# A third set of degree and source tables, and x turned without a copy

## The edit

`oh_lo` and `oh_hi` get three sets instead of two, and DVE fills a set for unit e when PE is done with unit e - 3, no longer e - 2. PE transposes each tile of x straight from `X`; ACT's copy into `xs` goes. To make room, the 32-bit iota of the windows gives way to the bf16 one, the zero tile halves (the store that clears `y_scratch` reads it in rows of 512 bytes where they were 1024), and two small routing tables lie in tables of the layers that are no longer needed; the iota for one of them moves from the start to the hand-over after the second layer.

```diff
+TABS = 3
...
-        oh_lo = sb("oh_lo", [P, 2, 2, 4, P], BF16)
-        oh_hi = sb("oh_hi", [P, 2, 2, 4, NT], BF16)
-        xs = sb("xs", [P, D], F32)
+        oh_lo = sb("oh_lo", [P, TABS, 2, 4, P], BF16)
+        oh_hi = sb("oh_hi", [P, TABS, 2, 4, NT], BF16)
...
-        zero_s = sb("zero_s", [P, D], F32)
+        zero_s = sb("zero_s", [P, D // 2], F32)
...
+        ids_t = idx_t[:, 0:2 * NT].rearrange("p (t k) -> p t k", k=2)
+        vals_t = code_t[:, 0:2 * NT].rearrange("p (t k) -> p t k", k=2)
...
-            pool.iota(iota_w[:, :], pattern=[[1, WIN]], base=0, channel_multiplier=0,
-                      allow_small_or_imprecise_dtypes=True).then_inc(const_set, 1)
...
-            pool.iota(ids_t[:, :, :], pattern=[[P, NT], [N, 2]], base=0, channel_multiplier=1
-                      ).then_inc(const_set, 1)
...
             pool.wait_ge(sums_final, 2)
+            pool.iota(ids_t, pattern=[[P, NT], [N, 2]], base=0, channel_multiplier=1).then_inc(route_const, 1)
...
-            def copy_xs(L, i):
-                wait_count(act, x_turned, NT * L + i)
-                act.activation(xs[:, :], X[:, i, :], ACT.Copy).then_inc(xs_ready, 1)
...
-                    act.dma_start(y_d[2 * P * st:2 * P * (st + 1), :].rearrange("(p r) d -> p r d", p=P),
-                                  zero_s[:, :].unsqueeze(1).to_broadcast([P, 2, D])).then_inc(y_cleared, 16)
+                    act.dma_start(y_d[2 * P * st:2 * P * (st + 1), :].rearrange("(p r) (a d) -> p (r a) d", p=P, a=2),
+                                  zero_s[:, :].unsqueeze(1).to_broadcast([P, 4, D // 2])).then_inc(y_cleared, 16)
...
             def degrees(e):
-                b = e % 2
+                b = e % TABS
...
             def turn_x(L, i):
-                pe.wait_ge(xs_ready, NT * L + i + 1)
+                if L == 0 and i % SEVEN == 0:
+                    pe.wait_ge(x_in[i // SEVEN], 32 if i == NT - SEVEN else 16)
                 wait_count(pe, prep_done, NT * L + i)
                 for c in range(DC):
-                    last = pe.transpose(TB[:, c * P:(c + 1) * P], xs[:, c * P:(c + 1) * P], ident[:, :])
+                    last = pe.transpose(TB[:, c * P:(c + 1) * P], X[:, i, c * P:(c + 1) * P], ident[:, :])
...
+            pe.wait_ge(x1_ready, NT)
             for st in range(ST):
                 step(1, st)
...
                 v.tensor_tensor(onehot[:, st % 2, :, :],
-                                iota_w[:, :].unsqueeze(1).to_broadcast([P, GROUP, WIN]),
+                                iota_lo[:, :].unsqueeze(1).to_broadcast([P, GROUP, WIN]),
...
             def degree_one_hots(e, t):
-                wait_count(dve, hist_done, e - 1)
+                wait_count(dve, hist_done, e - TABS + 1)
...
-                            o[:, e % 2, s, :, :], io[:, :].unsqueeze(1).to_broadcast([P, QUAD, w]),
+                            o[:, e % TABS, s, :, :], io[:, :].unsqueeze(1).to_broadcast([P, QUAD, w]),
...
-                if u < 2:
+                if u < TABS:
                     dve.wait_ge(hist_done, HU)
                 else:
-                    dve.wait_ge(code_done, TD + QUAD * (u - 1))
+                    dve.wait_ge(code_done, TD + QUAD * (u - TABS + 1))
```

More of the change, by code:

```diff
@@ L211, in gnn_kernel @@
         ident = sb("ident", [P, P], F32)
-        iota_w = sb("iota_w", [P, WIN], F32)
         iota_lo = sb("iota_lo", [P, P], BF16)
@@ L224, in gnn_kernel @@
         ones_f = sb("ones_f", [P, P], F32)
-        ids_t = sb("ids_t", [P, NT, 2], I32)
-        vals_t = sb("vals_t", [P, NT, 2], F32)
         blk_n = sb("blk_n", [1, 1], I32)
@@ L381, in gnn_kernel @@
         prep_done = sem("prep_done")
-        xs_ready = sem("xs_ready")
         bias1_in = sem("bias1_in")
@@ L731, in _ @@
             pool.memset(upto, 1.0).then_inc(route_const, 1)
-            pool.wait_ge(route_const, 7)
+            pool.wait_ge(route_const, 8)
             pool.affine_select(out=upper, in_=upper, compare_op=ALU.is_gt, fill=0.0, base=0,
@@ L815, in keep_panels @@
                             n += 1
-            act.wait_ge(x_in[0], 16)
-            copy_xs(0, 0)
             act.wait_ge(fill_set, 2)
@@ L826, in _ @@
                     turned_x(0, st)
[L827 to L830, removed]
                     act.wait_ge(prep_mm, st + 1)
@@ L874, in _ @@
             in_sevens(act, NT, scale_h)
-            copy_xs(1, 0)
             for i in range(NT):
                 turned_x(1, i)
-                if i + 1 < NT:
-                    copy_xs(1, i + 1)
             def stage_sums(tiles):
@@ L980, in _ @@
         def _(pe):
-            pe.wait_ge(const_set, 7)
+            pe.wait_ge(const_set, 6)
             for n, (t, made) in enumerate(((srcF, 1), (srcF, 1), (dstF, 2), (dstF, 2))):
@@ L1062, in build @@
                     (a0, a1), (b0, b1) = HALVES
-                    pe.matmul(BB[0][:, 0:SPAN * (a1 - a0)], oh_lo[:, e % 2, 0, t, :], code[:, SPAN * a0:SPAN * a1],
+                    pe.matmul(BB[0][:, 0:SPAN * (a1 - a0)], oh_lo[:, e % TABS, 0, t, :], code[:, SPAN * a0:SPAN * a1],
                               start=start, stop=stop)
@@ L1066, in build @@
                         pe.wait_ge(evac_done, 2 * p)
-                    pe.matmul(BB[1][:, 0:SPAN * (b1 - b0)], oh_lo[:, e % 2, 0, t, :], code[:, SPAN * b0:SPAN * b1],
+                    pe.matmul(BB[1][:, 0:SPAN * (b1 - b0)], oh_lo[:, e % TABS, 0, t, :], code[:, SPAN * b0:SPAN * b1],
                               start=start, stop=stop).then_inc(code_done, 1)
             def turn_x(L, i):
-                pe.wait_ge(xs_ready, NT * L + i + 1)
+                if L == 0 and i % SEVEN == 0:
+                    pe.wait_ge(x_in[i // SEVEN], 32 if i == NT - SEVEN else 16)
                 wait_count(pe, prep_done, NT * L + i)
                 for c in range(DC):
-                    last = pe.transpose(TB[:, c * P:(c + 1) * P], xs[:, c * P:(c + 1) * P], ident[:, :])
+                    last = pe.transpose(TB[:, c * P:(c + 1) * P], X[:, i, c * P:(c + 1) * P], ident[:, :])
                 last.then_inc(x_turned, 1)
@@ L1154, in _ @@
             pe.wait_ge(sums_final, 2)
-            pe.wait_ge(route_const, 9)
+            pe.wait_ge(route_const, 10)
             pe.wait_ge(weights1_in, 32)
@@ L1388, in _ @@
             dve.wait_ge(weights_in, 4 * 16)
-            dve.wait_ge(const_set, 8)
+            dve.wait_ge(const_set, 6)
             def one_hots(L, st):
@@ L1413, in src_one_hots @@
                 e = HU + u
-                if u < 2:
+                if u < TABS:
                     dve.wait_ge(hist_done, HU)
                 else:
-                    dve.wait_ge(code_done, TD + QUAD * (u - 1))
-                v.tensor_tensor(oh_lo[:, e % 2, 0, :, :], iota_lo[:, :].unsqueeze(1).to_broadcast([P, QUAD, P]),
+                    dve.wait_ge(code_done, TD + QUAD * (u - TABS + 1))
+                v.tensor_tensor(oh_lo[:, e % TABS, 0, :, :], iota_lo[:, :].unsqueeze(1).to_broadcast([P, QUAD, P]),
                                 lohi_t[:, 0, t:t + QUAD].unsqueeze(2).to_broadcast([P, QUAD, P]), ALU.is_equal
@@ L1637, in _ @@
             far_windows(1)
-            dve.wait_ge(route_const, 9)
+            dve.wait_ge(route_const, 10)
             dve.wait_ge(y_back, 32 * SEVEN)
```

## The program it belongs to

```python
# layer 1
summed = segment_sum(x[src], dst, num_segments=n)
deg = segment_sum(ones, dst, num_segments=n)
agg = summed / maximum(deg, 1.0)[:, None]
out = concatenate([x, agg], axis=-1) @ weight
x = layernorm(x + out / norm(out) + bias)
# layer 2
deg_out = clip(segment_sum(ones, src, num_segments=n), 1.0)
h = x * rsqrt(deg_out)[:, None]
m = segment_sum(h[src], dst, num_segments=n) * rsqrt(deg_in)[:, None]
t = m @ W_gc + b_gc + x @ W_res + b_res
y = t + moe_ff(t)            # top 2 of 64 experts
x = layernorm(x + batchnorm(y))
```

## Where the time went without the edit

| quantity | before |
|---|---|
| time, median of 3 runs | 2372.14 us (2368.64 to 2375.89) |
| the profiled execution's own time | 2374.81 us |
| span of its profile | 2373.0 us |
| PE busy | 1987.9 us (84%) |
| DVE busy | 1388.3 us (59%) |
| POOL busy | 1465.5 us (62%) |
| ACT busy | 448.6 us (19%) |
| mean granted TensorE clock | 0.935 of full speed |

### Its profile

The page is one execution under the profiler, slowest core; times in us unless marked ns, Lnnn a source line. Parts: engine busy times, 40 slices in busy tenths (PEclk is TensorE's granted clock), DMA queues, the critical chain, the costliest instruction groups (busy, mean ns, idle before and its releaser), DMA issues.

```text
span 2373.0 us, 49715 instructions
## 1 busy us (share of the span) xinstructions
PE 1987.9 (84%) x15386; PEld 1752.7 (74%) x15386; DVE 1388.3 (59%) x3693; ACT 448.6 (19%) x1261; POOL 1465.5 (62%) x1418
## 2 busy tenths in 40 slices
PE   2899999999998573899999999987745989999847
PEld 1788888888988452788988889976634777877635
DVE  6877777777885487566566655523651333333285
ACT  0221122212210053000000000002421222222227
POOL 5777676766777574777777777773773444444400
PEclk9999999999999796999999999987967999999959
DMA  5344343434434404333333333362215786466763
GB/s 174 114 129 125 115 121 107 122 101 122 128 96 131 139 2 149 109 114 112 108 108 109 105 105 112 105 208 67 50 29 152 244 271 191 132 205 192 243 216 109
DMA packets 220192, 312.71 MB, mean 132 GB/s; under 512 B 47442, under 2 KB 165257, under 8 KB 220028
## 3 DMA queue, kind: packets, MB, share of 16 engines
q0 software_dynamic: 61648, 155.25, 22.2%
q1 hardware_dynamic: 103388, 101.82, 13.2%
q10 hardware_dynamic: 54992, 53.49, 7.5%
HBM read 297.96 MB, written 57.83 MB: 150 GB/s over the span
## 4 chain that ended last, share of the span: by engine, by line
PE 50%; DVE 19%; issue 9%; DMA 9%; POOL 6%; DVEq 5%; SPq 2%; ACT 1%; POOLq 0%; another core or an unknown queue 0%; ACTq 0%
PE bank L1016 14%; PE bank L1046 13%; DMA acc<-x_scratch,acc 5%; POOL gath L680 5%; PE bank L1237 4%; PE bank L1246 4%; DVE oh_lo L1404 3%; PE bank L1063 3%; PE bank L1067 3%; PE bank L1138 2%; DVE codes L1426 2%; DVEq L1433 2%; PE bank L1080 2%; DVE oh_hi L1404 2%; DVEq L1457 2%
## 5 line engine op out<-in xcount | busy, mean ns | idle before, releaser
L680 POOL DMA_INDIRECT gath<-in_x_dram,idx_t x512 | 569.4, 1112 | 224.6 <-issue 128.7
L680 POOL DMA_INDIRECT gath<-h_scratch,idx_t x512 | 530.8, 1037 | 192.4 <-issue 140.2
L1016 PE MATMUL bank<-onehot,gath 128*128 128x128 f32 x4096 | 523.5, 287 | 29.4 <-DMA gath<-h_scratch,idx_t 22.5
L1046 PE MATMUL bank<-Y,X 128*128 128x128 f32 x4312 | 534.9, 277 | 0.0
L1046 PEld LDWEIGHTS bank<-Y,X 128*128 128x128 f32 x4312 | 519.9, 193 | 15.4 <-issue 0.9
L1016 PEld LDWEIGHTS bank<-onehot,gath 128*128 128x128 f32 x4096 | 496.7, 200 | 40.4 <-DMA gath<-h_scratch,idx_t 31.3
L1404 DVE TENSOR_TENSOR oh_lo<-iota_lo,lohi_t 128x512 bf16<-128x512 bf16 x392 | 268.6, 685 | 69.4 <-PE bank L1028 50.1
L1438 DVE TENSOR_TENSOR acc<-acc,bank 128x256 f32 x256 | 107.3, 419 | 283.3 <-issue 264.9
L1063 PE MATMUL bank<-codes,oh_lo 128*128 128x400 bf16 x408 | 140.8, 346 | 107.4 <-DVE oh_hi L1404 48.0
L773 POOL DMA_INDIRECT y_scratch<-acc x96 | 97.1, 1012 | 212.9 <-DVE acc L1805 207.4
L1237 PE MATMUL bank<-acc 128*128 128x128 f32 x1552 | 203.5, 285 | 0.1
(11 more groups left out here) (231 smaller groups left out, 2306.2 us busy)
## 6 DMA issues: line engine op xcount, KB each, us to landing
acc<-in_L_gnn_w_dram SPq DMA_DIRECT2D x101, 512.0 KB
acc<-in_L_gnn_w_dram ACTq DMA_DIRECT2D x96, 512.0 KB
y_scratch<-zero_s ACTq DMA_DIRECT2D x49, 256.0 KB
y_scratch<-bias_s SPq DMA_DIRECT2D x98, 128.0 KB
Y<-y_scratch SPq DMA_DIRECT2D x14, 896.0 KB, 12.9
acc<-in_L_gnn_b_dram ACTq DMA_DIRECT2D x96, 128.0 KB
gath<-in_x_dram,idx_t POOLq DMA_INDIRECT x512, 2.8
gath<-h_scratch,idx_t POOLq DMA_INDIRECT x512, 2.8
```

The source lines that it names most:

```text
L680: pool.indirect_dma_start(out=gath[:, half, k, :], out_offset=None, in_=table, in_offset=bass.IndirectOffsetOnAxis(ap=idx_t[:, TD + t:TD + ...
L1016: last = pe.matmul(WINB[half][:, (q * DC + c) * WIN:(q * DC + c + 1) * WIN], gath[:, half, k, c * P:(c + 1) * P], onehot[:, half, k, :], s ...
L1046: last = pe.matmul(DB[w % 2][:, c * P:(c + 1) * P], X[:, h, c * P:(c + 1) * P], panel[:, w % 2, h, :], start=(h == 0), stop=(h == NT - 1))
```

## Forecast, written ahead of the run

The prediction saw PE, DVE and POOL almost level in the first layer, PE and DVE waiting for each other's tables in turn. Sum: 2372 - 25 + 0 = 2347 us, with 2318 to 2370 holding it 8 times in 10.

## On the chip

Slower: a run takes 0.63% more time than it did.

| | before | after |
|---|---|---|
| time, median of 12 runs | 2372.47 us (2366.1 to 2379.95) | 2386.27 us (2378.02 to 2398.26) |
| after / before | | 1.0063, 95% interval 1.0044 to 1.0082 |
| span of the profiled execution | 2373.0 us | 2381.2 us |
| first layer: gathers on POOL, busy | 569.4 us | 617.7 us |
| first layer: end of the last gather | 809.72 us | 820.18 us |

The kernel is slower, and the loss arises in the first layer: its last gather ends 10.5 us later, and the whole span is 8.2 us longer.

A forecast was written before the change was run, and what follows sets the result against it.

The forecast's parts named there:

- A third set lets DVE fill the next set during its 48.6 us, so its tables lie ready.: First layer, DVE's table builds: the wait for a free set becomes filling time; 25 us gain taken for the kernel.
- The upper bound is PE's 58.5 us.: First layer: PE's waits for DVE's tables, 31.0 us before panel builds and 27.5 before degree matmuls, cap the gain.
- A faster PE also starts gathers earlier: First layer's end: POOL's gathers stood 71.0 us behind PE's sums, so the gain can reach the layer's end.
- The rival named on the slower side: Clearing store in 512-byte rows delays gathers, 40 ns more for each of 512, about 2392 us; slower had chance 0.09.
- The second layer: DVE never idles ahead of its source table there, so the third set was claimed worth nothing.
- ACT's copy: Turning of x in the second layer: it never waits and ACT is far from the limit; dropping the copy gains nothing.
- the moved iota: Hand-over after the second layer: adds an estimated 1 us; the iota dropped at the start returns about as much.

## Review

### Why the prediction was wrong

**The main cause.** The change was slower (2386.27 against 2372.47 us), where 25 us less were forecast, because the third set let DVE build its tables at moments when POOL's gathers begin. A gather that begins under one of DVE's compares is held up until the compare is over: it took 1.39 us under an `oh_lo` compare and 1.70 us under the window compare, against 0.95 us beside an idle DVE. Between 45 and 765 us, 161 and 52 gathers began there; before it was 124 and 18. Of the 256 first-layer gathers over 1.1 us, 254 ended 0.78 to 0.86 us after a DVE instruction's end. The first layer's 512 gathers so took 617.7 us where they took 569.4, and the last one ended 10.5 us later. With the rest of the change kept and two sets again, the kernel took 2375.19 us and the gathers 1124 ns; with three sets in SBUF but DVE held back as for two, 2375.3 us and 1125 ns. The latter's gathers were as short as before, and of the 3 us that its time lies above the time before no run shows the cause.

The Trainium skill's page "SBUF — State Buffer", section "Who interferes with whom", says that a DVE instruction with two SBUF inputs contends with a GpSimd instruction that reads SBUF, and that issue order decides which of the two is blocked. The trace agrees with the first: the compares have two tables in SBUF as inputs, each gather reads its indices from `idx_t` in SBUF, and beside the drains, one of whose inputs is a PSUM bank, gathers took 0.95 us. With the second it agrees in part: a gather that took 5.91 us was still held while nine compares ran that had begun after it. That it is a port to SBUF, and not another thing that DVE's instructions hold, was argued and not tested; the code tables, which read one SBUF tensor, held gathers too (33 of the 256).

**"A third set lets DVE fill the next set during its 48.6 us, so its tables lie ready."** The prediction took DVE's wait for a free set of tables as time in which tables for PE get ready. The first half held: that wait went from 48.6 us to nothing. The second failed. PE's waits for tables, of which 25 us were to go, went from 58.5 to 51.8 us only. In DVE's order the tables of a step's second unit stand behind the drain of the windows, and the drain waits for PE's sums of the step before; DVE now merely arrives there sooner, and its idle time ahead of the drain rose from 44.6 to 115.6 us. At one such step PE waited 2.48 us where it had waited 2.70.

**"The upper bound is PE's 58.5 us."** All of PE's waits for DVE's tables in the first layer were taken as the bound, which was nearly twice too large. Of these, 27.2 us are waits of the degree matmuls after 700 us, where the dense work ends and the gathers set the pace; they were still 25.8 us after the change. Only 30.5 us lay between 100 and 700 us, and 26.0 us of them were left. PE did gain there: 5.9 us late at the 9th step, it ended the 49th step's sums at 652.7 us, against 652.6 before. The waits should have been split at 700 us before they were added.

**"A faster PE also starts gathers earlier."** This step turned the sign. POOL's wait of 71.0 us behind PE's sums was taken as slack that a gain could use. It did shrink, to 18.0 us, but a gather's length was taken as fixed, and it isn't: the same time came back as gathers of 1206 ns. POOL's account of the layer is +48.3 us busy and -37.2 us idle. At the 49th step the gathers were 6.9 us ahead of the end of PE's sums, where they had been 14.4; by the 59th PE was waiting for them and was 10 us late (766.9 against 756.9 us). Instead of a gain of 25 us, the first layer became 10.5 us longer.

**The rival named on the slower side** had the place right (the gathers) and the cause wrong. It put 40 ns more for each gather, an estimate that no row shows, down to the clearing store in rows of 512 bytes; the gathers grew by 94 ns, and with rows of 1024 bytes and three sets they still took 1196 ns and the kernel 2383.96 us. That its 2392 us lie near the time measured is luck.

**The second layer, ACT's copy, the moved iota.** These held. The second layer's gathers run from first to last in 691.4 us against 694.3. From the last gather of the second layer to POOL's first store of a routing slot 38.9 us pass, against 38.7. With two sets, all this together measured 1.0016 (0.9999 to 1.0033), so at most a few us.

### What to carry to other kernels

A wait that another buffer can remove is worth removing only if what stands next in that engine's order is free to run; look there first. Where POOL issues gathers beside DVE, the length of a gather is no constant: sort the gathers by what DVE runs when they begin, before you count POOL's waits as slack. And split a sum of waits by stage before it becomes a bound.

### What was not expected of the hardware

The gather's time hangs on the moment at which it begins. Beside an idle DVE or its drains it took 0.95 us in the first layer of every kernel of this study; under the 1.21 us window compare single gathers took 1.83 us. Such a gather ends some 0.82 us after the compare does, so the hold is as long as what is left of the compare. Under the code tables (0.42 us each) and the `oh_hi` compares (0.35 us) it cost little, 1.04 to 1.09 us, because these are short: code tables held gathers in the same way. In an unbroken run of DVE instructions one gather was held for 5.91 us.
